# One probe of the second top-p search moves to ScalarE, and two probes go

**Trace summary.** The page is one execution under the profiler, slowest core; times in us unless marked ns, Lnnn a source line. Parts: engine busy times, 40 slices in busy tenths (PEclk is TensorE's granted clock), DMA queues, the critical chain, the costliest instruction groups (busy, mean ns, idle before and its releaser), DMA issues. The chain is left out here.

```text
span 3612.3 us, 72142 instructions
## 1 busy us (share of the span) xinstructions
PE 3197.4 (89%) x30534; PEld 2253.6 (62%) x30534; DVE 2451.5 (68%) x3780; ACT 1450.5 (40%) x2090; POOL 427.0 (12%) x569
## 2 busy tenths in 40 slices
PE   8799999979787999977789977678999799899999
PEld 5699999934374444445465743458889767544444
DVE  7789898745488788039999992769999733233332
ACT  4767776545433322232222211247676433111111
POOL 1200000012152010026111210210000000000000
PEclk9999999999898999989899988789999999999999
DMA  7531111043341000034322310820110231111110
GB/s 287 168 132 53 42 53 36 21 166 121 137 152 65 18 24 18 18 110 152 114 76 91 99 59 15 318 81 29 45 42 28 64 112 53 73 61 61 61 61 32
DMA packets 173584, 302.35 MB, mean 84 GB/s; under 512 B 66896, under 2 KB 100560, under 8 KB 165984
## 3 DMA queue, kind: packets, MB, share of 16 engines
q1 hardware_dynamic: 146528, 210.08, 17.8%
q0 software_dynamic: 26768, 88.10, 6.3%
HBM read 200.42 MB, written 96.67 MB: 82 GB/s over the span
## 5 line engine op out<-in xcount | busy, mean ns | idle before, releaser
L1636 PE MATMUL o<-Xa,WT 128*128 128x512 f32 x1024 | 446.6, 594 | 0.0
L1002 PE MATMUL room<-R,above 128*128 128x195 bf16 x2048 | 405.8, 252 | 31.6 <-DVE under L928 31.6
L537 ACT ACTIVATE M<-arow,fac 128x2048 bf16<-128x2048 f32 x192 | 372.3, 1995 | 138.4 <-PE room L713 137.9
L713 PE MATMUL room<-R,M 128*128 128x66 bf16 x12288 | 389.7, 193 | 12.8 <-issue 7.7
L713 PEld LDWEIGHTS room<-R,M 128*128 128x128 bf16 x12288 | 386.7, 97 | 14.7 <-issue 8.5
L1660 PE MATMUL zps<-XW,edges 128*128 128x256 bf16 x3072 | 345.9, 276 | 46.8 <-DMA edges<-tiles_dram 18.3
L1793 DVE SCALAR_TENSOR_TENSOR below<-E,th 128x2048 bf16<-128x2048 f32 x160 | 386.2, 2469 | 1.4
L1660 PEld LDWEIGHTS zps<-XW,edges 128*128 128x128 bf16 x3072 | 303.5, 99 | 92.3 <-issue 47.4
L1636 PEld LDWEIGHTS o<-Xa,WT 128*128 128x128 f32 x1024 | 193.9, 191 | 240.5 <-issue 240.5
L857 ACT ACTIVATE above<-arow,fac 128x1024 bf16<-128x1024 f32 x256 | 276.0, 1138 | 92.3 <-PE room L1002 90.5
L1002 PE MATMUL room<-R,under 128*128 128x195 bf16 x1536 | 278.7, 254 | 0.0
(11 more groups left out here) (374 smaller groups left out, 5226.8 us busy)
## 6 DMA issues: line engine op xcount, KB each, us to landing
edges<-tiles_dram SPq DMA_DIRECT2D x64, 512.0 KB, 3.8
arow<-arow_dram SPq DMA_DIRECT2D x24, 1024.0 KB, 5.0
raw<-in_adj SPq DMA_DIRECT2D x16, 1024.0 KB, 5.4
a<-in_adj SPq DMA_DIRECT2D x16, 1024.0 KB, 7.0
XW<-parts SPq DMA_DIRECT2D x16, 768.0 KB, 8.1
x<-in_x SPq DMA_DIRECT2D x32, 256.0 KB, 5.2
seq_dram<-seq POOLq DMA_DIRECT2D x32, 256.0 KB, 3.2
seq<-seq_dram SPq DMA_DIRECT2D x128, 64.0 KB, 3.9
```

What stands on the lines that cost most here:

```text
L537: nc.scalar.activation(M[(NT * h + j) % NM][:], arow[h % 2][:], ACT.Relu, bias=fac[:, 5, j, h:h + 1], scale=STEEP) \
L713: ins = nc.tensor.matmul(acc[k][:, t % PER].rearrange("p v w -> p (v w)"), M[(NT * h + j) % NM][:, cols(t, P)], R[:, slot, j, p].rearrange ...
L1002: ins = nc.tensor.matmul(acc[k][:, side].rearrange("p q w -> p (q w)"), mask, rows.rearrange("p q w -> p (q w)"), start=(j == 0 and n == 0 ...
L1636: ins = nc.tensor.matmul(o[:], WT[u % 2][:, j, :], Xa[:, j, :], start=(j == 0), stop=(j == NT - 1))
```

**Starting point.**

| what | value |
|---|---|
| time, median of 3 (lowest to highest) | 3614.94 us (3613.64 to 3616.1) |
| profiled execution: time, span | 3614.22 us, 3612.3 us |
| granted TensorE clock, mean | 0.951 of full speed |
| TensorE matmul busy, whole span | 3197.4 us (89%) |
| VectorE busy, whole span | 2451.5 us (68%) |
| ScalarE busy, whole span | 1450.5 us (40%) |
| second top-p step, 1600 to 2100 us: VectorE busy per 100 us | 93.2, 93.5, 94.8, 93.5, 93.1 |
| same stretches: ScalarE busy | 27.5, 27.8, 26.2, 29.7, 20.3 |
| small operations of a probe there (L1818 to L1836), mean of one | 0.15 to 0.45 us |
| heads_attend_halves, 2500 to 2600 us: TensorE, VectorE busy | 91.5, 96.5 |

**Computes.**

```python
def _adj_from_feats(Xa, W1, W2, W3):
    logits = (Xa @ W1) @ W2 @ (Xa @ W3).T
    order = jnp.argsort(-logits, axis=1)
    vals = jnp.take_along_axis(logits, order, axis=1)
    probs = jax.nn.softmax(vals, axis=1)
    csum = jnp.cumsum(probs, axis=1)
    k_i = jnp.sum(csum < 0.9, axis=1) + 1
    keep = jnp.arange(n)[None, :] < k_i[:, None]
    ...
    return jax.nn.softmax(masked, axis=1)
...
for s in range(2):
    A = _adj_from_feats(Xa, W1, W2, W3)
    Xf = R @ Xf                 # R: adjacency + I, rows divided by their sums
    Xa = A @ Xa
    Z = Z + (Xf @ U1s[s] + Xa @ U2s[s])
```

**Patch.** There are three parts.

In the second step of `top_attention`, ScalarE takes the first probe of every group, at a threshold that is worked out from the sum of the logits and the sum of the exponentials. It makes a Relu pass and a Sign pass over each tile and forms the probe's sum from both. GpSimd and ScalarE work out the guess in small operations. VectorE takes this result, makes one probe at a threshold from a Newton step, and then three (six before) in the loop. The pieces of ScalarE's work stand between walk units in groups 0, 2 and 3, and behind the exponentials in group 1. The units are now 22, 9, 9 and 8, and their loops are written out. The logits of the last tile of each group are formed one tile earlier. A few buffers are shared, so the load of z waits for the store of the buffer.

In both attention functions the tile `seq` gets a column of ones, so that one multiplication writes what a multiplication and a small copy wrote before.

In `heads_attend_halves` the pairs of tiles that have no `under` mask pass on VectorE (TensorE does three products for them in place of two) are (0, 3, 5) in twelve rounds and none in the last four; before they were (0, 4) in all 16.

```diff
-                nc.vector.tensor_tensor(rest[b][:, :, :, 0:DH], seq[b][:].unsqueeze(2).broadcast_to([P, HG, 2, DH]),
-                                        factor.broadcast_to([P, HG, 2, DH]), ALU.mult).then_inc(rest_done[b], 1)
-                nc.vector.tensor_copy(rest[b][:, :, :, DH:W], factor).then_inc(rest_done[b], 1)
+                nc.vector.tensor_tensor(rest[b][:], seq[b][:].unsqueeze(2).broadcast_to([P, HG, 2, W]),
+                                        factor.broadcast_to([P, HG, 2, W]), ALU.mult).then_inc(rest_done[b], 1)
...
-    ONE = (0, 4)
+    ONE = (0, 3, 5)
+    SPLITTING = ROUNDS - HG * HALVES
...
+    def without_under(r):
+        return ONE if r < SPLITTING else ()
...
-UNITS = ((16, 0, 0, 0), (20, 12, 12, 4))
+UNITS = ((16, 0, 0, 0), (22, 9, 9, 8))
+ABOVE = 1.2816
+STEP = 0.6 / 0.1755
+EDGE = 2e-6
...
+            def look_ahead(g, v, link, piece):
+                if piece == 0:
+                    act.wait_ge(spread_done, g + 1)
+                    nc.scalar.activation(dev[:], spread2[:], ACT.Sqrt).then_inc(dev_done, 1)
+                elif piece == 1:
+                    act.wait_ge(guess_done, g + 1)
+                    link.signals(nc.scalar.activation(per_mean[:], log_mean[:], ACT.Exp, scale=-1.0))
+                    link(nc.scalar.activation(ahead[:, 0, :], down[:], ACT.Exp, scale=-0.5))
...
+                elif piece <= G + 1:
+                    u = piece - 2
+                    link(nc.scalar.activation(scrap[:], E[v][:, u, :], ACT.Relu, bias=minus_th[:, u:u + 1],
+                                              accum_out=above_th[:, u:u + 1]))
+                    link(nc.scalar.activation(scrap[:], E[v][:, u, :], ACT.Sign, bias=minus_th[:, u:u + 1],
+                                              accum_out=signs[:, u:u + 1]))
...
+            def units_looking_ahead(lo, hi, g):
+                for w in range(lo, hi):
+                    unit(PASS0 + w // NT, w, w % NT, w // 2, w % 4)
+                    if w - lo < PIECES:
+                        look_ahead(g, g % 2, link_ahead, w - lo)
...
             for g in range(NG):
                 if last and 0 < g < NG - 1:
                     exps(g + 1, (g + 1) % 2)
-                units_written_out(max(until(g - 1), FIRST), until(g), unit)
+                    log_of_sums(g + 1, (g + 1) % 2)
+                    units_looking_ahead(until(g - 1), until(g), g + 1)
+                else:
+                    units_written_out(max(until(g - 1), FIRST), until(g), unit)
                 if last and g == 0:
                     exps(1, 1)
+                    log_of_sums(1, 1)
+                    for piece in range(PIECES):
+                        look_ahead(1, 1, link_ahead, piece)
                 serve(g, g % 2)
...
+                if last:
+                    take_first(g, link)
+                    narrow(Ev, link)
                 pr.passed(dve)
                 with dve.Fori(0, probes) as k:
-                    inner = Link(dve, order2, (g * probes + k) * NARROW)
+                    inner = Link(dve, order2, (g * probes + k) * (CHORD + NARROW))
+                    chord(inner)
                     narrow(Ev, inner)
...
-            top_attention(pr, c, 6, 0.1, 8.0, True, y_dram, keys1, keys_low, z1, z2, walks, room=keys0)
+            top_attention(pr, c, 3, 0.1, 8.0, True, y_dram, keys1, keys_low, z1, z2, walks, room=keys0)
```

More of the change, by code:

```diff
@@ L446, in heads_attend @@
         rest = [pr.sb(f"rest{b}", [P, HG, 2, W]) for b in range(4)]
-        seq = [pr.sb(f"seq{b}", [P, HG, DH]) for b in range(4)]
+        seq = [pr.sb(f"seq{b}", [P, HG, W]) for b in range(4)]
         arow = [pr.sb(f"arow{u}", [P, N]) for u in range(2)]
@@ L661, in factors @@
                 nc.vector.tensor_scalar(work[1], work[1], 0.0, None, ALU.max).then_inc(work_done, 1)
+            for b in range(4):
+                nc.vector.memset(seq[b][:, :, DH:W], 1.0).then_inc(ones_done, 1)
             dve.sem_inc(all_read, BANKS_ALL)
@@ L665, in _ @@
             dve.wait_ge(fac_done, 1)
+            dve.wait_ge(ones_done, 4)
             for four in range(NT // 4):
@@ L764, in heads_attend_halves, with masks_upto @@
     ROUNDS = H * HALVES
-    ONE = (0, 4)
+    ONE = (0, 3, 5)
     ONE_TILES = [2 * jp + v for jp in ONE for v in range(2)]
+    SPLITTING = ROUNDS - HG * HALVES
     MASKS = 2 * PAIRS - len(ONE)
-    upto = [2 * (jp + 1) - sum(o <= jp for o in ONE) for jp in range(PAIRS)]
+    def without_under(r):
+        return ONE if r < SPLITTING else ()
+    def masks_upto(r, jp):
+        before = MASKS * min(r, SPLITTING) + 2 * PAIRS * max(r - SPLITTING, 0)
+        return before + 2 * (jp + 1) - sum(o <= jp for o in without_under(r))
     with pr.stage():
@@ L892, in _ @@
                 for g, t in first + second:
-                    if t in ONE_TILES:
+                    if t in ONE_TILES and g < GROUPS - 1:
                         negative(g, t)
@@ L991, in _, with products @@
         def _(pe):
-            def products(slot, half, j, k):
+            def products(r, slot, half, j, k):
                 m, v = j // 2 % NB, j % 2
                 sides = [(above[m][:, v, cols(k, P)], 0, R[:, slot, j, 0])]
-                if j // 2 in ONE:
+                if j // 2 in without_under(r):
                     sides.append((above[m][:, v, cols(k, P)], 1, less[:, slot, ONE_TILES.index(j)]))
@@ L1020, in round_of @@
                                 pe.wait_ge(sums_read, r * TH + k + 1)
-                            ins = products(slot, half, j, k)
+                            ins = products(r, slot, half, j, k)
                     ins.then_inc(mask_used, 1)
                 for j in range(2 * (PAIRS - LATE), NT):
-                    pe.wait_ge(rest_done[j % 4], 4 * (4 * g + j // 4) + 4)
-                pe.wait_ge(mask_done, r * MASKS + MASKS)
+                    pe.wait_ge(rest_done[j % 4], 3 * (4 * g + j // 4) + 3)
+                pe.wait_ge(mask_done, masks_upto(r, PAIRS - 1))
                 for k in range(TH):
                     for j in range(2 * (PAIRS - LATE), NT):
-                        ins = products(slot, half, j, k)
+                        ins = products(r, slot, half, j, k)
                         if k == TH - 1 and j % 2:
@@ L1404, in top_attention @@
         if last:
-            scaled = [pr.sb(f"scaled{u}", [P, HALF_D]) for u in range(2)]
-            z = [pr.sb(f"z{u}", [P, D]) for u in range(2)]
+            moments, ahead = [pr.sb(f"moments{u}", [P, 2, G]) for u in range(2)], pr.sb("ahead", [P, 2, G])
+            log_mean, per_mean, mean, spread2, dev, down, gain, unit_less, part = (pr.sb(n, [P, G]) for n in (
+                "log_mean", "per_mean", "mean", "spread2", "dev", "down", "gain", "unit_less", "part"))
+            th_ahead, minus_th, half_th, all_th, above_th, signs, with_all = (pr.sb(n, [P, G]) for n in (
+                "th_ahead", "minus_th", "half_th", "all_th", "above_th", "signs", "with_all"))
+            scrap = pr.sb("scrap", [P, N], BF16)
+            log_done, spread_done, dev_done, guess_done, ahead_done, order_ahead, order_guess = (pr.sem(n) for n in (
+                "log_done", "spread_done", "dev_done", "guess_done", "ahead_done", "order_ahead", "order_guess"))
+            scaled = rest
             zo, new = ([room[:, (2 * v + u) * D:(2 * v + u + 1) * D] for u in range(2)] for v in range(2))
@@ L1450, in units, with units_written_out @@
                 lo = end
-        def units_written_out(lo, hi, one):
+        def units_written_out(lo, hi, one, before=None):
             for w in range(lo, hi):
+                if before and w % NT == 0:
+                    before(PASS0 + w // NT)
                 one(PASS0 + w // NT, w, w % NT, w // 2, w % 4)
-        FIRST = 8 if last else 0
+        FIRST, PIECES = (8 if last else 0), G + 3
         block = pr.block()
@@ L1493, in _ @@
             for g in range(NG):
-                units(sp, until(g - 1), until(g), load_unit, load_parts if last else None)
+                if last:
+                    units_written_out(until(g - 1), until(g), load_unit, load_parts)
+                else:
+                    units(sp, until(g - 1), until(g), load_unit)
                 if g == 0 and last:
@@ L1563, in unit, with spreads, guess @@
                     pool.dma_start(walked_dram[cols(t, P), half], onward[u][:]).then_inc(onward_stored[u], 16)
-            for g in range(NG):
-                units_written_out(until(g - 1), until(g), unit)
+            def spreads(g, v, link):
+                pool.wait_ge(log_done, g + 1)
+                link(nc.gpsimd.tensor_tensor(mean[:], moments[v][:, 0, :], moments[v][:, 1, :], ALU.add))
+                link(nc.gpsimd.tensor_scalar(mean[:], mean[:], 1.0 / N, None, ALU.mult))
+                link(nc.gpsimd.tensor_tensor(mean[:], mean[:], nmx[v][:], ALU.add))
+                link(nc.gpsimd.tensor_tensor(spread2[:], log_mean[:], mean[:], ALU.subtract))
```

(92 more changed lines are left out.)

53 lines of the change are left out of this document (30 added, 23 removed).

**Effect.** The edit saved 1.2% of the run time.

The time after is 3572.26 us (median of 3, 3569.51 to 3575.7). The ratio to the kernel before is 0.9883, with a 95% interval of 0.986 to 0.9905: 42.7 us less. The profiled execution has a span of 3567.8 us (3612.3 before) and a mean granted TensorE clock of 0.958 of full speed (0.951 before). What the change does to the number of probes is this: VectorE makes four in each group where it made six, and ScalarE makes one, so a group has five probes in all. One has moved and one has gone.

The account below looks back on a forecast made before the run. VectorE was taken to set the pace in the second top-p step, TensorE in the first attention stage; TensorE waits for VectorE's under-masks in half-row attention. Sum: 3615 - 28 - 13 - 2 = 3572 us, range 3540 to 3598.

Parts of the forecast that it names:

- the half-row attention: Half-row attention stage, where TensorE waits 31.6 us for VectorE's under-masks: fewer mask passes and small copies, expected 13 us less.
- VectorE set the pace of the second top-p step: Second top-p step: VectorE 93% busy from about 1603 to 2195 us, TensorE idle 45.1 us ahead of the last group's weights.
- VectorE's saving: Second top-p step: six probes become four, the first paying about 3 us; some 27 us less per group, 108 over four.
- most of this saving would not arrive: Second top-p step: of VectorE's 108 us, 28 us are left at the end.
- start of the last values product: End of the second top-p step: starts near 2160 us in place of 2188.
- The first values product: Second top-p step: at 1796 us in place of 1759, as ScalarE serves group 0 only after group 1's passes.
- VectorE's wait for the first result: Group 0, second top-p step: ScalarE's passes end near 1640 us; VectorE, ready at 1603, waits some 35 us.
- VectorE and TensorE are nearly level: Second top-p step, from the first values product on: neither engine is far ahead of the other.
- the stall inside the second group's walk units: Second top-p step: TensorE's 11.9 us of idle time inside the second group's walk units goes.
- The first attention stage: First attention stage: it is TensorE's, so only 2 us less expected.
- The way to slower: Four probes leave some group's bracket too wide; 24 halvings run, about 270 us, giving near 3840 us; chance of slower 0.07.

**Why the prediction was right.**

The forecast was 3572 us, between 3540 and 3598, and 3572.26 us was measured. The cause of the outcome is shown by undoing it: with VectorE's six probes put back and ScalarE's probe and the Newton step taken out, all else kept, the kernel took 3600.33 us, so 28.1 of the 42.7 us come from the shorter searches of the second top-p step. Most of the rest comes from the half-row attention: with its old choice of pairs put back alone the kernel took 3584.2 us. The main mechanism and the total held; that the total was met to 0.3 us is luck, since in the traces the step gave 33.0 us (28 forecast), the half-row attention 13.0 (13) and all that stands ahead of the step 2.8 us more (2 us less forecast), and this adds up to nearly the same.

- The forecast had VectorE set the pace of the second top-p step, and it did. (For each of four groups of rows VectorE searches a threshold and masks the weights; TensorE turns the masked weights, makes the values product from them, and fills the time between groups with walk units, pieces of the product R @ Xf.) It showed as 45.1 us of idle TensorE ahead of the last group's weights, and as 0 after the change. With six probes put back, 29.0 us stood there again.
- VectorE's saving was forecast as some 27 us in a group, 108 us in four, and 98 us of busy time went (566.5 to 468.3). The forecast's own terms, two probes of 13.9 us less about 3 us for taking ScalarE's result, give 24.8 us in a group and 99 in four; the 27 does not follow from them.
- That most of this saving would not arrive held: 28 us forecast for the step, 33.0 in the trace, 28.1 in the time by undoing it. The forecast set a start of the last values product after against the start of the last weights before (2188); like for like, that product moved from 2191.6 to 2160.0 us. The reason given, ScalarE's new work in the way of the old, held as well, in part. The first values product was forecast at 1796 us for ScalarE's sake and began at 1787.7 (1762.7 before), once ScalarE, which had been busy with its probe for group 1 until 1785.4, had copied the turned weights. Making the eight passes of this probe twice put 17.3 us on the step. VectorE's wait for the first result was forecast as 35 us and was 39.6.
- "VectorE and TensorE are nearly level" from there on was off. TensorE is the later one by 13 us at the last group (masks begun at 2144.3 us, weights taken at 2157.7). The forecast had left out a stop of 12.2 us inside group 2's units, where TensorE waits for a transfer that stands in the queue behind the reload of the walk's operand. With the old shares of units the stop is not there, and the engines are level: TensorE waits 0.2 us for the last masks. The forecast also let the stall inside the second group's walk units go (11.9 us before); it shrank to two pieces of 3.0 and 2.4 us.
- The forecast gave the units' new shares among the four groups (22, 9, 9 and 8) no term of their own. They are no help: at the old shares of 20, 12, 12 and 4, with the new search, the kernel took 3565.31 us, and the step was 5.7 us shorter in the trace. The idle stretch ahead of the last group was filled by the shorter search, not by the four more units.
- The half-row attention was forecast at 13 us less and gave 13.0; the forecast named its terms but did not add them up, so the exact match says little. With the old pairs put back alone that stage grew by 10.4 us, and TensorE's wait for the under-masks from 13.3 to 31.9 us; so the choice of pairs is most of it, as forecast.
- The first attention stage was forecast at 2 us less. It gave nothing that can be told from scatter: its main products took 576.1 us from first to last before, 575.4 after, and 574.0 to 576.6 in the six other kernels with the column of ones. The second top-p step's first unit started 2.8 us later, and in those six between 1594.6 and 1601.1 us, against 1595.2 before. Between 300 and 600 us TensorE waited for nothing in either trace, so VectorE's small copies were off the path there.
- The way to slower, a bracket still too wide after the probes, so that 24 halving probes run, did not come. It is real: with four probes on VectorE and neither ScalarE's probe nor the Newton step, two groups ran the halvings, TensorE stood idle for 258 and 262 us, and the kernel took 4053.28 us.

**What to carry to other kernels.**

When work moves from a full engine to an idle one, look at the order in which the receiving engine serves the others, not at its busy share: ScalarE was 40% busy in the step after the change (264.9 of 658 us), and yet when 17 us of passes were added to it, in either of two places, the step grew by 17.3 and 16.3 us, because its serial stream held the copies that TensorE waited for. Give fillers their places by the transfers they start as well as by the gap they fill: one unit across a boundary brought a 12 us stop, and the shares without it made the step 5.7 us shorter. And relieving an engine by 98 us does not give 98 us back: the step gained 33. The partner had waited 45 us for it at the last group, and the move put a new wait of 12.5 us elsewhere.

**What the runs showed of the hardware.**

VectorE's pass of a probe was longer when a GpSimd operation was still running as the pass began. In the second top-p step after, all 14 passes that began so took 2.75 to 3.36 us; the other 50 took 2.34 or 2.35, also where a GpSimd operation began later inside them, save one of 3.25. Before, it was 22 passes of 2.74 to 3.36 us and 74 of 2.34 or 2.35. VectorE's operations on 4 or 8 elements take 0.16 us, and up to 1.86 beside GpSimd. VectorE's timeline after, in a probe of group 0:

```profile
1677.55 2.35 DVE L1917 SCALAR_TENSOR_TENSOR below<-E,th 128x2048 bf16<-128x2048 f32 x1
...
1679.82 2.75 DVE L1917 SCALAR_TENSOR_TENSOR below<-E,th 128x2048 bf16<-128x2048 f32 x1
...
1688.91 1.86 DVE L1961 TENSOR_TENSOR under<-under,cand_u 128x8 f32<-128x8 f32 x1
```

and GpSimd's, over the same time:

```profile
1678.63 1.79 POOL L1568 TENSOR_TENSOR split<-rest,split 128x256 bf16<-128x256 f32 x1
...
1681.30 1.80 POOL L1588 TENSOR_TENSOR rest<-onward,split 128x256 f32<-128x256 f32 x1
...
1689.38 0.68 POOL L1588 TENSOR_TENSOR rest<-onward,split 128x256 f32<-128x256 f32 x1
```

The first of these rows was still running when the pass at 1679.82 us began. The same GpSimd instruction (L1588) took 1.80 us when begun inside a pass that it outlasted, and 0.68 us beside the small operation, which was the one to be stretched. A step of the search, its small operations and its four passes, costs from 12.7 us (begun at 1797.7, where no walk units run) to 17.3 us (begun at 1673.9, beside them): the walk units that fill TensorE's gap lengthen the search that makes the gap. The Trainium skill ("SBUF — State Buffer", section "Who interferes with whom") says that a VectorE instruction with two SBUF inputs contends with a GpSimd instruction that reads SBUF; these rows agree, at 0.4 us more for the second pass shown and 1.7 us more for the small operation.
